# A decoder's expert router: logits with the router's weights stationary, batched bfloat16 comparisons for the token list, and the tile loop's copy ahead of its pick

## The edit

The logits are computed turned: four windows (512 tokens) at a time are transposed, the router's weights (128x8) are stationary and 512 columns stream; the 8x512 result is copied out and turned back by four small transposes. The comparisons for the list are made in batches of 8 blocks and written in bfloat16; the token number is split into a row part (ScalarE) and a block part (GpSimd), both made from one f32 comparison of VectorE, and put together after the sum. In the loop the copy of the turned rows comes ahead of the pick of the share, which moves behind the copy of the hidden values; a gather now waits for the share's pick instead of the copy. The scratch memory is laid out anew, part of it in the space of x.

```diff
-LIST_BUFS = 3
+BATCH = 8
             @block.gpsimd
-                for n in range(WINDOWS * TOPK):
-                    b, k = divmod(n, TOPK)
-                    if n >= LIST_BUFS:
-                        pool.wait_ge(list_added, n - LIST_BUFS + 1)
-                    nc.gpsimd.tensor_scalar(is_tile[:, n % LIST_BUFS, :], w["tile_no"][:, 0:TILES], place[:, 1, k, b:b + 1], w["token"][:, b:b + 1],
-                                            ALU.is_equal, ALU.mult).then_inc(is_tile_ready, 1)
+                for j in range(batches):
+                    size = [P, BATCH, TILES]
+                    pool.wait_ge(same_ready, j + 1)
+                    nc.gpsimd.tensor_tensor(is_tile[:, j * BATCH:(j + 1) * BATCH, 1, :], same[:, j % 2 * BATCH:j % 2 * BATCH + BATCH, :],
+                                            w["block_no"][:, j * BATCH:(j + 1) * BATCH].unsqueeze(2).broadcast_to(size), ALU.mult).then_inc(far_marked, 1)
             @block.tensor
-                for b in range(WINDOWS + 2):
-                    if b < WINDOWS:
...
-                        for c in range(DC):
-                            mm = nc.tensor.transpose(turned[b % ahead][:, c, :], xn[:, b, c * P:(c + 1) * P], core.ident[:])
...
-                    if b >= 2:
-                        pe.wait_ge(xT_ready, b - 1)
-                        for c in range(DC):
-                            mm = nc.tensor.matmul(logits_ps[:, b - 2, :], xT[:, (b - 2) % ahead, c, :], w["router"][:, c, :], start=(c == 0), stop=(c == DC - 1))
+                def turn_logits(g):
+                    pe.wait_ge(turned_ready, g + 1)
+                    for b in range(G):
+                        mm = nc.tensor.transpose(logits_ps[:, g * G + b, :], turned_logits[:, b * P:(b + 1) * P], core.ident[0:EXPERTS, 0:EXPERTS])
+                    mm.then_inc(logits_full, 1)
+                def logits(n):
+                    g, c = divmod(n, DC)
+                    pe.wait_ge(xT_ready, n + 1)
+                    if c == 0 and g:
+                        pe.wait_ge(turned_ready, g)
+                    mm = nc.tensor.matmul(turned_logits_ps[:], w["router"][:, c, :], xT[:, n % 2, :], start=(c == 0), stop=(c == DC - 1))
+                    mm.then_inc(turned_full, 1)
+                for n in range(GROUPS * DC + 2):
+                    if n < GROUPS * DC:
+                        g, c = divmod(n, DC)
+                        if n >= 4:
+                            pe.wait_ge(xT_ready, n - 3)
+                        for b in range(G):
+                            pe.wait_ge(xn_ready, g * G + b + 1)
+                            mm = nc.tensor.transpose(turned[n % 4][:, b * P:(b + 1) * P], xn[:, g * G + b, c * P:(c + 1) * P], core.ident[:])
+                        mm.then_inc(xT_full, 1)
+                    if n >= 2:
+                        logits(n - 2)
+                    if n >= 5 and n % 2:
+                        turn_logits((n - 5) // 2)
+                turn_logits(GROUPS - 1)
...
-                    nc.tensor.matmul(list_ps[:], is_place[:, n % LIST_BUFS, :], is_tile[:, n % LIST_BUFS, :], start=(n == 0),
-                                     stop=(n == WINDOWS * TOPK - 1)).then_inc(list_added, 1)
+                    mm = nc.tensor.matmul(list_ps[:], is_place[:, j % 4 * BATCH + at, :], is_tile[:, n, :, :], start=(n == 0), stop=(n == blocks - 1))
+                    if at == BATCH - 1:
+                        mm.then_inc(list_added, 1)
             @block.scalar
-                    nc.scalar.copy(xT[:, b % ahead, :, :], turned[b % ahead][:]).then_inc(xT_ready, 1)
+                for n in range(GROUPS * DC):
+                    g, c = divmod(n, DC)
+                    act.wait_ge(xT_full, n + 1)
+                    if n >= 2:
+                        act.wait_ge(turned_full, n - 1)
+                    nc.scalar.copy(xT[:, n % 2, :], turned[n % 4][:]).then_inc(xT_ready, 1)
+                    if c == 0 and g:
+                        act.wait_ge(turned_full, 2 * g)
+                        if g >= 2:
+                            act.wait_ge(logits_full, g - 1)
+                        nc.scalar.copy(turned_logits, turned_logits_ps[:]).then_inc(turned_ready, 1)
...
+                for j in range(batches):
+                    act.wait_ge(same_ready, j + 1)
+                    nc.scalar.activation(is_tile[:, j * BATCH:(j + 1) * BATCH, 0, :], same[:, j % 2 * BATCH:j % 2 * BATCH + BATCH, :], ACT.Copy,
+                                         scale=w["row_no"][:]).then_inc(rows_marked, 1)
             @block.vector
-                for n in range(WINDOWS * TOPK):
...
-                    v.tensor_scalar(is_place[:, n % LIST_BUFS, :], w["tile_no"][:], place[:, 0, k, b:b + 1], None, ALU.is_equal).then_inc(is_place_ready, 1)
+                dve.wait_ge(out_set, 32)
+                for j in range(batches):
+                    if j >= 4:
+                        dve.wait_ge(list_added, j - 3)
+                    if j >= 2:
+                        dve.wait_ge(rows_marked, j - 1)
+                        dve.wait_ge(far_marked, j - 1)
+                    size = [P, BATCH, TILES]
+                    v.tensor_tensor(same[:, j % 2 * BATCH:j % 2 * BATCH + BATCH, :], w["tile_no"][:, 0:TILES].unsqueeze(1).broadcast_to(size),
+                                    place_of(1, j).unsqueeze(2).broadcast_to(size), ALU.is_equal).then_inc(same_ready, 1)
+                    size = [P, BATCH, P]
+                    v.tensor_tensor(is_place[:, j % 4 * BATCH:j % 4 * BATCH + BATCH, :], w["tile_no"][:].unsqueeze(1).broadcast_to(size),
+                                    place_of(0, j).unsqueeze(2).broadcast_to(size), ALU.is_equal).then_inc(is_place_ready, 1)
...
-                v.tensor_scalar(listed, list_ps[:], -1.0, None, ALU.add).then_inc(step, 1)
+                v.tensor_scalar(far, list_ps[:, 1, :], float(P), -1.0, ALU.mult, ALU.add).then_inc(step, 1)
+                v.tensor_tensor(listed, list_ps[:, 0, :], far, ALU.add).then_inc(step, 1)
...
 the loop over tiles
                     if t >= 2:
-                        pool.wait_ge(rT_ready, t - 1)
+                        pool.wait_ge(share_ready, t - 1)
...
                 def copy_rows(i, k):
                     dve.wait_ge(rT_full, 2 * i + k + 1)
+                    nc.vector.tensor_copy(rowsT[:, k % 2, :, :], rT_ps[:]).then_inc(rT_ready, 1)
+
+                def pick_share(i, k):
                     at = bass.ds(2 * i + k, 1)
                     nc.vector.tensor_tensor(picked[:, k % 2:k % 2 + 1, :], rows[:, k % 2:k % 2 + 1, D:ROW], chosen[:, at, :], ALU.mult).then_inc(picked_ready, 1)
                     dve.wait_ge(picked_ready, 2 * i + k + 1)
                     nc.vector.tensor_reduce(share[:, k % 2:k % 2 + 1], picked[:, k % 2:k % 2 + 1, :], AX.X, ALU.add).then_inc(share_ready, 1)
-                    nc.vector.tensor_copy(rowsT[:, k % 2, :, :], rT_ps[:]).then_inc(rT_ready, 1)
...
                     copy_result(i, k - 1, first)
                     copy_rows(i, k + 1)
                     copy_hidden(i, k)
+                    pick_share(i, k + 1)
```

More of the change, by code:

```diff
@@ L1119, in moe_blocks @@
             xn = rsb("xn", [P, WINDOWS, ROW])
-            ahead = 3
-            xT = rsb("xT", [P, ahead, DC, P])
+            space = rsb("space", [P, 7 * WINDOWS * EXPERTS])
             shape = [P, WINDOWS, EXPERTS]
-            prob, t8 = (rsb(n, shape) for n in ("prob", "t8"))
+            per = WINDOWS * EXPERTS
+            xT = space[:, 0:2 * TOK].rearrange("p (n t) -> p n t", t=TOK)
+            turned_logits = space[0:EXPERTS, 2 * TOK:3 * TOK]
+            prob, t8, run0, run1 = (space[:, k * per:(k + 1) * per].rearrange("p (b e) -> p b e", e=EXPERTS) for k in range(4))
+            listed, empty, far = (space[:, 4 * per + k * TILES:4 * per + (k + 1) * TILES] for k in range(3))
             spans = chosen[:].rearrange("p t e -> p (t e)")
-            per = WINDOWS * EXPERTS
             hot1, hot2 = (spans[:, k * per:(k + 1) * per].rearrange("p (b e) -> p b e", e=EXPERTS) for k in range(2))
             hot = prob
-            run = [rsb(f"run{i}", shape) for i in range(2)]
+            run = [run0, run1]
             c1 = dict(zip(("best", "total", "p1", "p2", "first", "gap"), core.tmp))
@@ L1133, in moe_blocks @@
             slot_i = spans[:, 2 * per:2 * per + TOPK * WINDOWS].bitcast(I32).rearrange("p (k b) -> p k b", k=TOPK)
-            halves = [run[1][:].rearrange("p b e -> p (b e)")[:, i * 4 * WINDOWS:(i + 1) * 4 * WINDOWS] for i in range(2)]
+            halves = [run[1].rearrange("p b e -> p (b e)")[:, i * 4 * WINDOWS:(i + 1) * 4 * WINDOWS] for i in range(2)]
             place_i, place = (t.rearrange("p (a k b) -> p a k b", a=2, k=TOPK) for t in (halves[0].bitcast(I32), halves[1]))
[L1136 to L1141, removed]
+            of_tile = t8.rearrange("p b e -> p (b e)")[:, 0:TILES]
+            blocks = WINDOWS * TOPK
+            batches = blocks // BATCH
```

(109 more changed lines are left out.)

5 lines of the change are left out of this document (1 added, 4 removed).

## The program it belongs to

```python
xf = hidden_states.reshape(-1, d)                 # 4096 x 256, normalised
logits = xf @ router_w.T                          # 4096 x 8
probs = jax.nn.softmax(logits, axis=-1)
top_w, top_idx = jax.lax.top_k(probs, 2)
top_w = jax.nn.softmax(top_w, axis=-1)
combine = jnp.sum(jax.nn.one_hot(top_idx, E) * top_w[..., None], axis=1)
h = jax.nn.silu(jnp.einsum('td,efd->tef', xf, w1))
y = jnp.einsum('tef,edf->ted', h, w2) * expert_scale[None, :, None]
x = x + jnp.einsum('te,ted->td', combine, y)
```

## The kernel as it stood

| | |
|---|---|
| median of 3 runs | 3099.46 us (3098.52 to 3099.89) |
| profiled execution, its own time | 3094.36 us |
| its span | 3092.5 us, mean granted clock 0.955 |
| router, first transpose to last logits | 2358.2 to 2396.2 us |
| router, chain on VectorE up to the places | 2396.2 to 2415.9 us |
| router, list of tokens | 2415.9 to 2455.5 us |
| loop over tiles | from 2460.4 us to the end, 8.6 us a tile |
| a GpSimd product of 512 f32 per partition | 1.04 us (L400) |
| a 128x128 f32 transpose in the loop (L1439) | eight in 1.04 us |

### One profiled run, no edit

One profiled execution on the slowest core, in us unless ns is written; L12 is line 12 of the kernel. 1 busy time (PEld: TensorE's weight loads), 2 busy tenths in 40 slices (PEclk: granted clock), 3 DMA queues, 4 the chain that ended last, 5 costly groups with the idle time before them and its releaser, 6 DMA issues. The chain is left out here.

```text
span 3092.5 us, 49836 instructions
## 1 busy us (share of the span) xinstructions
PE 2743.0 (89%) x15780; PEld 1875.2 (61%) x15781; DVE 1538.0 (50%) x3354; ACT 1168.5 (38%) x4438; POOL 904.5 (29%) x928
## 2 busy tenths in 40 slices
PE   6888879889889979999999997988888699999998
PEld 3555545545468767777776775444446566666665
DVE  5556566666653335444545445767774522222222
ACT  3344446565642224333443334656554011111111
POOL 2343333243322202221222112323321533333332
PEclk8989989999999989999999999999997599999999
DMA  4000000000000010000000003000005211111111
GB/s 161 0 0 0 0 21 11 20 10 10 10 1 0 0 31 1 0 0 0 0 0 0 0 0 129 21 15 8 8 8 162 65 32 31 31 31 31 31 31 26
DMA packets 60189, 72.43 MB, mean 23 GB/s; under 512 B 13408, under 2 KB 52192, under 8 KB 59616
## 3 DMA queue, kind: packets, MB, share of 16 engines
q0 software_dynamic: 16000, 27.57, 4.6%
q1 hardware_dynamic: 44128, 44.09, 4.4%
HBM read 53.55 MB, written 18.09 MB: 23 GB/s over the span
## 5 line engine op out<-in xcount | busy, mean ns | idle before, releaser
L648 ACT ACTIVATE l1a_probs<-l1a_score,l1a_negmax 128x144 f32<-128x144 f32 x512 | 187.1, 383 | 336.1 <-DVE l1a_negmax L783 336.1
L1428 PE MATMUL tile_h<-moe_w,tile_rowsT 128*128 x576 | 267.8, 608 | 26.3 <-DVE tile_rowsT L1498 26.0
L1482 ACT ACTIVATE tile_hid<-tile_h 128x512 f32<-128x512 f32 x144 | 86.0, 597 | 531.5 <-PE tile_h L1428 531.5
L1450 PE MATMUL tile_y<-moe_w,tile_hidT 128*128 x1152 | 260.5, 379 | 0.6 <-DVE tile_hidT L1506 0.6
L1513 DVE TENSOR_SCALAR tile_res<-tile_y,tile_share 128x256 f32<-128x256 f32 x72 | 34.8, 484 | 452.4 <-PE tile_y L1450 452.4
L1450 PEld LDWEIGHTS tile_y<-moe_w,tile_hidT 128*128 128x128 f32 x1152 | 219.1, 190 | 60.6 <-issue 34.8
L1400 POOL DMA_INDIRECT out<-tile_res,moe_put x72 | 114.3, 1588 | 418.4 <-DVE tile_res L1513 418.4
L400 POOL TENSOR_TENSOR l1x_probs<-l1x_probs,l1x_rinv 128x512 f32<-128x512 f32 x128 | 133.1, 1040 | 299.5 <-DVE l1x_rinv L797 299.5
L398 POOL TENSOR_TENSOR l1a_mem_probs<-l1a_probs,l1a_rinv 128x64 f32<-128x64 f32 x128 | 37.4, 292 | 612.5 <-DVE l1a_rinv L799 612.3
L648 ACT ACTIVATE l1x_probs<-l1x_score,l1x_negmax 128x128 f32<-128x128 f32 x512 | 180.5, 375 | 91.7 <-DVE l1x_negmax L783 91.7
L648 ACT ACTIVATE l0x_probs<-l0x_score,l0x_negmax 128x128 f32<-128x128 f32 x512 | 180.5, 375 | 90.2 <-DVE l0x_negmax L783 90.0
(11 more groups left out here) (302 smaller groups left out, 6779.8 us busy)
## 6 DMA issues: line engine op xcount, KB each, us to landing
moe_w<-in_moe_w POOLq DMA_DIRECT2D x8, 1024.0 KB, 14.6
moe_w<-in_moe_w SPq DMA_DIRECT2D x8, 1024.0 KB, 12.8
moe_table<-route_xn SPq DMA_DIRECT2D x1, 4224.0 KB, 14.2
l0x_ctx<-in_ctx SPq DMA_DIRECT2D x8, 512.0 KB, 3.7
l1x_ctx<-in_ctx SPq DMA_DIRECT2D x8, 512.0 KB, 3.7
out<-x_res SPq DMA_DIRECT2D x1, 4096.0 KB, 14.2
x_res<-in_x SPq DMA_DIRECT2D x1, 3584.0 KB, 16.3
l0x_mask_words<-in_key_mask SPq DMA_DIRECT2D x8, 256.0 KB, 3.8
```

What stands on the lines that cost most here:

```text
L648: nc.scalar.activation(probs[:, s % held, n, :], score[s % ring][:, n, 0:keys], ACT.Exp, bias=negmax[:, s % held, n:n + 1], accum_out=rsum ...
L1428: mm = nc.tensor.matmul(h_ps[half][:], rowsT[:, k % 2, c, :], w1[:, c, bass.ds(e * HID + half * 512, 512)], start=(c == 0), stop=(c == DC ...
L1450: mm = nc.tensor.matmul(y_ps[:], hidT[:, f, :], w2[:, f, bass.ds(e * D, D)], start=(f == 0), stop=(f == FC - 1))
L1482: nc.scalar.activation(hid[:, half * 512:(half + 1) * 512], h_ps[half][:], ACT.Silu).then_inc(h_ready, 1)
```

## Forecast, written ahead of the run

All three changed stretches (logits, list, loop) were taken to lie on the path to the end; savings of 7 + 15 + 18 = 40 us gave 3060 us, range 3048 to 3079.

## Timing with the edit

Faster: a run takes 1.2% less time than it did.

The changed kernel takes 3061.18 us, median of 4 runs (3057.2 to 3064.19), where the kernel before takes 3098.99 us in the same comparison: a ratio of 0.9878, 95% interval 0.9861 to 0.9895, 37.8 us less. The profiled execution took 3060.47 us with a span of 3058.7 us.

What follows compares the result with a forecast made beforehand.

Steps and rivals of the forecast that it cites:

- The loop (18 us forecast): Loop over tiles: copying the turned rows ahead of the pick saves 0.26 us on about 70 tiles, 18 us.
- The list (15 us forecast): Router's token list, paced by GpSimd: 39.6 us before, 24 us taken for the batched form, 15 us saved.
- the 28 us case: Token list: if GpSimd's products, about 1.2 us each, exclude VectorE's, it takes 28 us, against 19 if nothing collides.
- The logits (7 us forecast): Router's logits stage: 38 us becomes 31 as long products raise the clock, 7 saved; about 50 us at 1.2 GHz.
- the forecast's own terms for TensorE's work: Logits stage at 2.4 GHz: 16 products of 512 columns 14.8 us, transposes 7.7, small turns about 3.5.
- waits for ScalarE's copy: Logits stage: TensorE's waits for ScalarE's copy, about 3 us of the 31.
- The start and end: Logits stage: the prediction allowed 2 us for a slow start.
- a forecast of 31: Logits stage: products 14.8, transposes 7.7, turns about 3.5, waits about 3, slow start 2: 31 us.

## Afterwards

### Why the prediction was right

The kernel went from 3098.99 to 3061.18 us, and its main cause is two gains of like size: the loop over tiles became 17.8 us shorter, about 0.27 us a tile, and the list of tokens 14.5 us. The logits gave 5.8 us. The forecast was 3060 us, from 18, 15 and 7. The loop came out by its mechanism; the list's number was partly luck, as two oversized prices made up for a wrong guess, and the logits gained less than forecast.

**The loop (18 us forecast).** The claim was that the pick of the share, which VectorE did ahead of the copy that releases TensorE's next hidden layer, costs 0.26 us a tile. A tile went from 8.603 to 8.332 us. With the loop's change alone, on the old router, the kernel was 18.6 us faster and a tile took 8.333 us. With the pick put right behind the copy instead of behind the hidden values' copy it was 8.334 us. So only the order of copy and pick counts. The forecast's remark that gathers can be later for free held: they now wait for the share and still land in time. Per tile the gain is 0.27 us, over some 70 tiles 18.9 us; the loop got 17.8 because its first hidden layer, at a clock that had not risen yet, took 6.53 us instead of 5.44. That layer's time goes with when the clock rises and not with the change: in the seven traces of the kernel before, the changed one and their variants it is 5.20 to 6.60 us, and 5.44 and 6.59 with the loop as before. The copy still sets the pace, though the profile shows TensorE idle for only 0.17 us or nothing ahead of a hidden layer: in all but a few of the 72 turns, before the change and after it, the hidden layer starts 0.24 to 0.29 us after the copy's end. That fits the whole 0.27 us coming through. The scaling of the result, 0.48 us on VectorE, still stands ahead of the copy; no run moved it.

**The list (15 us forecast).** GpSimd paced the old list with 64 operations of 0.6 us, and batches of eight on VectorE were priced at 19 us if GpSimd's products collide with nothing, at 28 us if the two take turns, and taken at 24. From the first comparison to the last operation it became 25.72 us, from 40.19. With the loop and the list changed and the logits as before, the whole kernel was 33.6 us faster, 15.0 us more than with the loop alone. The runs showed that they do take turns. A comparison of 576 elements took 1.70 us beside GpSimd's product and 0.76 us alone, and with the product taken off GpSimd (the block part then lacks its factor) a batch went from 2.76 to 1.81 us and the stretch from 25.72 to 18.10 us. The middle of the two cases was a guess at how often they meet; the answer is every batch, which was the 28 us case. It was not 28 us because both of its prices were too high: the two comparisons of a batch were put at 1.98 us and took 1.81, and a turn of GpSimd was put at 1.2 us and cost 0.95 (2.76 less 1.81). So the 24 us lay near the measured time by luck. Which part of the gain is the batches' and which bfloat16's, no run parts. The Trainium skill, "SBUF — State Buffer", section "Who interferes with whom", says that a VectorE instruction with two SBUF inputs contends with a GpSimd instruction that reads SBUF, that such contention is an exclusive lock, and that issue order decides who blocks. The trace agrees: the 1024-element comparison, which started first, kept 1.21 us, and GpSimd's product, beginning 0.15 us behind it, showed 2.06 us; the next comparison then had to wait in turn.

**The logits (7 us forecast).** The claim was that 16 products of 512 columns, which take four windows of 128 tokens at a time, gain because they raise TensorE's clock from 1.2 to 2.4 GHz; otherwise the stage would take 50 us (the forecast's own terms for TensorE's work, doubled, make 52). It took 32.74 us instead of 38.49, with the granted clock at 1.00 from 2370 us on where it had been 0.50. With the old form put back into the changed kernel the stage took 38.50 us at 0.50. With eight unused products of 512 columns ahead of the old form, in the kernel before, the clock rose to 1.00, stayed while some eight windows passed at 0.62 us each, and fell back to 0.50 with TensorE busy without a gap; the other windows took 1.17 us. So the old form, transposes mixed with 8-column products, neither raises the clock nor keeps it up, and the gain goes with the clock of the new form. At 0.62 us the 32 windows of the old form would need about 20 us, an estimate, less than the new form takes: the new form is the dearer one at a like clock. What it would take at 1.2 GHz no run shows. Nor is it shown that the long products raised the clock: it rose at about 2366.3 us, when the first of them had run for half a microsecond (from 2365.80) and TensorE had done twelve transposes and nothing else for 3 us before. The Trainium skill, "TensorE: Matmul & The Clock Gate", section "Part 4: PE-mode transpose", says that the upper clock does not engage for transposes. The fall above, with transposes and 8-column products alone on TensorE, would agree, though no run here parts the two; the rise right behind twelve transposes speaks against it.

The term that was mis-sized is TensorE's time between its operations in the logits stage, put at 3 us as waits for ScalarE's copy. It is 4.7: a group of four windows takes 3.71 us, of which two products are 1.90, eight transposes 0.88 and the four small turns 0.34, which leaves 0.59, times 8. Of the 0.59 us, 0.44 lie ahead of the group's first product, which waits for ScalarE's copy of the logits of the group before; the other 0.15 lie ahead of the second product, where the profile shows no wait for a copy. The start and end took 2.5 us where 2 were put; the transposes and turns were 1.4 us cheaper than priced together, the products 0.4 dearer. So 32.2 us from the first transpose on, for a forecast of 31.

### What to carry to other kernels

Ahead of the copy that releases the busiest engine, do nothing that can be done behind it: a pick of 0.3 us cost 0.27 us in every turn. In a stage of many small products on TensorE look at the granted clock before counting work; the form with more columns can be the faster one, and wide products at the start did not keep the clock up for transposes mixed with 8-column products. A profile that no longer names a wait has not shown that it is gone: compare the end of the one operation with the start of the other. Before giving GpSimd a share of a stage in which VectorE runs two-input operations, price the two as taking turns, and compare with ScalarE doing it: with GpSimd's product moved there a batch took 1.81 us instead of 2.76.

### What the runs showed of the hardware that was not expected

With eight wide products put ahead of the logits stage of the kernel before, TensorE, busy 100% by the profile (2.00 of 2.00 us), dropped from a granted clock of 1.00 to 0.50 while it did only 128x128 transposes and 8-column products: its last wide product ended at 2365.98 us, the clock fell at about 2371.6 us. The changed kernel's logits stage, with TensorE busy for less (22.30 of 26.00 us) but with 512-column products among the work, kept 1.00. Its clock had risen when TensorE had done twelve 128x128 transposes in 3 us and half a microsecond of the first wide product; in the kernel before, transposes mixed with 8-column products filled TensorE for 35 us (2360 to 2395 us) and left it at 0.50.

The bfloat16 products of the changed list (64, with 144 columns, eight in 1.12 us) ran at a clock of 0.50 and did not set the pace: TensorE was busy for 8.94 of 25 us in that stretch. VectorE's comparison of 1024 elements took 1.21 us with a bfloat16 output. By an estimate from f32 outputs, an f32 one would have taken as long: 8 elements took 0.16 us and 576 took 0.76 us, about 1.06 ns for each further element, so 1024 would take 1.23 us.
